# Attention on two pairs of heads at a time, with 512 moving columns

## The edit

Two neighbouring pairs of heads are worked on together. Keys and values of both come from matmuls of 512 moving columns; the query tiles are 512, 482 and 256 tokens; the summed matrix takes two matmuls per pair and chunk, in which the moving operand holds the high and the low part of the values side by side (260 columns in the first attention, 256 in the second). The weights of keys and values have four slots and the query's have a place of their own. At the end of an attention the result tiles of the last two pairs are interleaved with four units of the output projection, where there were three (two in the second attention). The gated MLP takes the new query tiles too. The core of the diff:

```diff
-NT = 3
-TW = 418
-TM = NT * TW
+CUTS = (0, 512, 994, N)
+NT = len(CUTS) - 1
+TM = N
...
-            for j in J:
-                for t in range(1, NT):
-                    if j and QB + t == DEN[0]:
-                        e.wait_ge(*at_out[j - 1, 0])
-                    query(j, t)
-                e.wait_ge(*low[V][j])
-                e.wait_ge(*low[K][j])
-                if j:
-                    e.wait_ge(*at_out[j - 1, 2])
-                for c in range(TC):
...
-                    for a, b in ((xh, w.lo), (xl, w.hi), (xh, w.hi)):
-                        for k in range(KC):
-                            m = e.matmul(bank[KVB + c % 3][0:r, 0:W2], a[:, k, tok],
-                                         b[:, K:V + 1, k * P:(k + 1) * P], start=n == 0, stop=n == 3 * KC - 1)
...
-                    for n, (a, b) in enumerate(((kvl, kvh), (kvh, kvl), (kvh, kvh))):
-                        m = e.matmul(bank[6][:, 0:KW], a[0:r, c, 0:P], b[0:r, c],
-                                     start=c == 0 and n == 0, stop=c == TC - 1 and n == 2)
...
+            def keys(j, c):
+                n, o = chunk_nth[j, c], bank[c % 2][0:rows_of(c)]
...
+                cut = lambda w, k: w[:, :, k * P:(k + 1) * P]
+                for k in range(KC):
+                    e.matmul(o, xl[:, k, tokens(c)], cut(wh, k), start=k == 0, stop=False)
+                for k in range(KC):
+                    e.matmul(o, xh[:, k, tokens(c)], cut(wh, k), start=False, stop=False)
+                if c == 0:
+                    e.wait_ge(*low[2 * j + 1, V])
+                for k in range(KC):
+                    m = e.matmul(o, xh[:, k, tokens(c)], cut(wl, k), start=False, stop=k == KC - 1)
...
+            def gather(j, c):
...
+                for q in range(2):
+                    o = bank[4 + q][:, 0:2 * (KW - P)] if softly else bank[4 + q][:, 0:W2]
+                    for h in (1, 0):
+                        m = e.matmul(o, kv[0:r, h, s, q, 0:P], kv[0:r, :, s, q, P:KW if softly else W2],
+                                     start=c == 0 and h == 1, stop=c == TC - 1 and h == 0)
...
+            for j in J:
+                a, b = 2 * j, 2 * j + 1
+                for t in T:
+                    if t or j:
+                        query(a, t)
+                    if j:
+                        attend(a - 1, t)
+                for c in C:
+                    keys(j, c)
+                    if c >= 2:
+                        gather(j, c - 2)
+                gather(j, TC - 2)
+                query(b, 0)
+                gather(j, TC - 1)
+                query(b, 1)
+                attend(a, 0)
+                attend(a, 1)
+                query(b, 2)
+                attend(a, 2)
+            attend(B, 0)
+            begin_out(0)
+            begin_out(1)
+            attend(B, 1)
+            begin_out(2)
+            begin_out(3)
+            attend(B, 2)
```

More of the change, by code:

```diff
@@ L149, in blocks, with __init__, make_hi, make_lo @@
         return cut(self.hi), cut(self.lo)
+class Query:
+    def __init__(self, raw, place):
+        self.raw, self.hi, self.lo = raw[:, 0], *place
+    def make_hi(self, e):
+        return e.activation(self.hi, self.raw, ACT.Copy)
+    def make_lo(self, e):
+        return e.tensor_tensor(self.lo, self.raw, self.hi.bitcast(F32), ALU.subtract)
+    def begin(self, e, ps, xh, xl):
+        cut = lambda w: [w[:, k * P:(k + 1) * P] for k in range(KC)]
+        return product(e, ps[:, 3, 0:width(0)], (cut(self.hi), cut(self.lo)), parts(xh, xl, 0))
 def product(e, out, w, x):
@@ L262, with __init__ @@
     signals = {}
[L264 to L267, removed]
+    def __init__(self, p, units, width, raw, slots, ahead, kept, made=0, more=None):
+        there = kept.shape[2] * D // width
+        own = p.sb("w", [P, 2, units - there, width], F32R) if units > there else None
+        old = [kept[:, h].rearrange("p s (h n) -> p (s h) n", n=width) for h in range(2)]
         self.hi, self.lo = ([old[h][:, u] if u < there else own[:, h, u - there] for u in range(units)] for h in range(2))
@@ L353, in sort_and_embed @@
         first = Ahead(p, raw.rearrange("p s (h n) -> p (s h) n", n=NH), U, "first")
[L354 to L357, removed]
+        w = Resident(p, KC, NH, first.raw, KC, first, kept)
+        ahead, query = Ahead(p, raw, [2, 0, 1, 3]), Query(raw, place)
+        q_high, q_low, begun = (p.raises(n_, ["q"]) for n_ in ("q_high", "q_low", "begun"))
         xb, xn = flat(xb), room.take([P, 2, D], F32)
@@ L435, in _ @@
                 if c == 9:
-                    for s in (1, 2):
+                    for s in (1, 2, 3):
                         e.wait_ge(*gathered[6 + s])
@@ L456, in _ @@
             e.wait_ge(*offs["offs"])
-            e.wait_ge(*fill["fill"])
+            e.wait_ge(*fill.last())
         @block.gpsimd
@@ L502, in add @@
                     e.wait_ge(*picked[i])
-                a = e.matmul(part, eye[0:EP, 0:EP], flat(loc[0:EP, i % LR, 3 * j:3 * j + 3]),
+                a = e.matmul(part, eye[0:EP, 0:EP], flat(loc(i)[0:EP, 3 * j:3 * j + 3]),
                              start=m == 0, stop=m == len(groups) - 1)
@@ L1384, in _, with attention @@
                 e.tensor_copy(counted, cacc[:, 0:NBUCK * TP]).then_inc(counts.sem)
[L1387 to L1392, removed]
+def attention(nc, tag, xh, xl, at, w_dram, bq_dram, bkv_dram, softly, raw, first, then, xr, xr_free, kept, ps, begun, place, onto, beside=None, taken=(), room=None):
+    PAIRS, SLOTS, RING = KC, 4, 3
+    W2, KW = 2 * P, 2 * P + 2
+    K, V, Q = 0, 1, 2
+    MADE = range(4)
@@ L1393, in attention @@
     with Phase(nc, tag) as p:
         p.take(*first.loaded, *taken, begun)
[L1395 to L1399, removed]
+        J, C, T = range(PAIRS // 2), range(TC), range(NT)
+        A, B = PAIRS - 2, PAIRS - 1
+        made = [(0, K), (0, V), (1, K), (1, V), (1, Q)]
+        for j in J[1:]:
+            a, b = 2 * j, 2 * j + 1
+            made += [(a, K), (a, V), (b, K), (a, Q), (b, V), (b, Q)]
@@ L1400, in attention @@
+        line = [(0, Q)] + made
+        nth = {u: n for n, u in enumerate(line)}
+        chunks = [(j, c) for j in J for c in C]
+        tiles = [(q, t) for q in range(PAIRS) for t in T]
+        outs = tiles[:-2 * NT] + [(A, 0), (A, 1), (B, 0), (A, 2), (B, 1), (B, 2)]
+        chunk_nth, tile_nth, out_nth = ({u: n for n, u in enumerate(o)} for o in (chunks, tiles, outs))
         ld, consts = p.raises("ld", ["bq"], 16), p.raises("consts", [("mask", 0), ("mask", 1), "kv"])
         bld = p.raises("bld", J, 16)
-        loaded = [p.raises(f"loaded{s}", J[1:], 16) for s in range(3)]
@@ L1403, in attention @@
[L1403 to L1409, removed]
+        loaded = [p.raises(f"loaded{s}", line[SLOTS + s::SLOTS], 16) for s in range(SLOTS)]
@@ L1410, in attention @@
+        arrived = lambda u: first.loaded[nth[u]][u[0] * 3 + u[1]] if nth[u] < SLOTS else loaded[nth[u] % SLOTS][u]
+        high, low = p.raises("high", made), p.raises("low", made)
+        q_done, at_done = p.raises("q_done", tiles[1:]), p.raises("at_done", tiles)
+        q_raw, q_exp, q_map, q_high, q_low = (p.raises(n, tiles) for n in ("q_raw", "q_exp", "q_map", "q_high", "q_low"))
+        kv_done, m_used = p.raises("kv_done", chunks), p.raises("m_used", chunks)
         kv_raw, kv_exp, kv_map = (p.raises(n, chunks) for n in ("kv_raw", "kv_exp", "kv_map"))
@@ L1428, in attention @@
         bank = [ps[:, b] for b in range(8)]
-        NUM, DEN = (7, 0, 2), (5, 1, 6)
-        KVB, QB = 0, 3
-        MADE = range(3)
+        q_bank = lambda q, t: bank[3 - tile_nth[q, t] % 2][:, 0:width(t)]
+        wh, wl = kept[:, 0], kept[:, 1]
         ar, oh, ol, out_bank = onto
-        pairs_in, at_high, at_low = p.raises("pairs_in", ["pairs"], 16), *(p.raises(n, ["pairs", "last"]) for n in ("at_high", "at_low"))
+        pairs_in, at_high, at_low = p.raises("pairs_in", ["pairs"], 16), *(
+            p.raises(n, ["pairs", "six", "last"]) for n in ("at_high", "at_low"))
@@ L1434, in attention, with num_den @@
         o_high, o_low = p.raises("o_high", MADE), p.raises("o_low", MADE)
-        more = Ahead(p, raw, range(4, 7), "more")
-        part = slice(0, PAIRS - 1)
+        ahead, more = Ahead(p, raw, MADE), Ahead(p, raw, range(4, KC), "more")
+        out = Weights(raw, kept)
+        part = slice(0, A)
         MW = W2 if softly else P
+        assert width(2) * 2 <= 512
         block = p.block()
+        def num_den(q, t):
+            if t == 2:
+                b = bank[0 if q % 2 == 0 else 1 if q == B else 7]
+                return b[:, 0:width(t)], b[:, width(t):2 * width(t)]
+            n, d = ((7, 6), (4 if softly else 6, 5))[t]
+            return bank[n][:, 0:width(t)], bank[d][:, 0:width(t)]
@@ L1440, in _, with kv_slot, held, load @@
+        def kv_slot(u):
+            return 2 * (u[0] % 2) + u[1]
+        def held(w, u):
+            return place[w] if u[1] == Q else kept[:, w, kv_slot(u)]
         @block.sync
         def _(e):
```

(200 more changed lines are left out.)

519 lines of the change are left out of this document (242 added, 277 removed).

## The program it belongs to

```python
# layer 0, 16 heads of 64
q = _feature_map(hidden_states @ Wq.T + bq)      # elu(x) + 1
k = _feature_map(hidden_states @ Wk.T + bk)
v = hidden_states @ Wv.T + bv
KV = jnp.einsum('bhsd,bhsm->bhmd', k, v)
Z = 1.0 / (jnp.einsum('bhsd,bhd->bhs', q, k.sum(axis=2)) + 1e-06)
attn = jnp.einsum('bhsd,bhmd,bhs->bshm', q, KV, Z)
return attn.reshape(bsz, tgt_len, EMBED_DIM) @ Wo.T + bo
# layer 1
q = jax.nn.relu((x @ q_w.T + q_b).reshape(b, s, H, HD))
k = jax.nn.relu((x @ k_w.T + k_b).reshape(b, s, H, HD))
v = (x @ v_w.T + v_b).reshape(b, s, H, HD)
kv = jnp.einsum('bshd,bshe->bhde', k, v)
out = jnp.einsum('bqhd,bhde->bqhe', q, kv).reshape(b, s, D)
return out @ o_w.T + o_b
```

## Where the time went without the edit

| what | value |
|---|---|
| the profiled execution, first to last instruction (span) | 2384.0 us |
| median of the timed runs | 2386.88 us |
| TensorE matmul busy | 2223.8 us, 93% of the span |
| VectorE busy | 1569.4 us, 66% |
| ScalarE busy | 993.6 us, 42% |
| TensorE in 130 to 300 us (first attention) | 167.08 of 170 us |
| TensorE in 300 to 500 us (first attention) | 196.24 of 200 us |
| TensorE in 540 to 600 us (projection and graph counts) | 49.63 of 60 us, granted clock 0.86 |
| TensorE in 1800 to 2000 us (second attention) | 200.00 of 200 us |
| VectorE in 300 to 500 us, in 1800 to 2000 us | 127.12 us, 73.58 us |

### One profiled run, no edit

One profiled execution on the slowest core, in us unless ns is written; L12 is line 12 of the kernel. 1 busy time (PEld: TensorE's weight loads), 2 busy tenths in 40 slices (PEclk: granted clock), 3 DMA queues, 4 the chain that ended last, 5 costly groups with the idle time before them and its releaser, 6 DMA issues. The chain is left out here.

```text
span 2384.0 us, 33666 instructions
## 1 busy us (share of the span) xinstructions
PE 2223.8 (93%) x12602; PEld 1960.8 (82%) x12602; DVE 1569.4 (66%) x2603; ACT 993.6 (42%) x1551; POOL 255.9 (11%) x258
## 2 busy tenths in 40 slices
PE   7999999997978999976999999969999999989998
PEld 5799999986856778775888888857799999978897
DVE  8756666678858888867999999966733333345422
ACT  4132322227735554426888888840122222221120
POOL 0067773000000000020000000011000000000000
PEclk9999999998988999968999999979999999999999
DMA  5432221114448545164554644155311111134224
GB/s 185 151 92 49 55 43 41 34 61 155 148 138 316 225 178 221 47 234 158 196 195 172 221 180 171 45 165 173 108 61 57 49 40 63 65 102 143 74 85 146
DMA packets 114541, 300.35 MB, mean 126 GB/s; under 512 B 18818, under 2 KB 45562, under 8 KB 114374
## 3 DMA queue, kind: packets, MB, share of 16 engines
q1 hardware_dynamic: 103494, 276.68, 33.4%
q0 software_dynamic: 10880, 21.48, 3.3%
HBM read 295.37 MB, written 124.20 MB: 176 GB/s over the span
## 5 line engine op out<-in xcount | busy, mean ns | idle before, releaser
L1516 PE MATMUL ps<-kept,xh 128*128 128x256 f32 (+1 forms) x2560 | 331.7, 281 | 6.7 <-DVE xr L1703 6.7
L1516 PEld LDWEIGHTS ps<-kept,xh 128*128 128x128 f32 (+1 forms) x2560 | 314.2, 186 | 9.0 <-issue 8.9
L2504 DVE TENSOR_TENSOR ex_wl<-exlast,ex_wh 128x1024 fp32r<-128x1024 f32 x216 | 252.6, 1219 | 8.7 <-ACT ex_wh L2571 8.0
L157 PE MATMUL ps<-xh,kept 128*128 128x418 f32 x1056 | 218.9, 354 | 7.3 <-PEq L73 6.2
L2571 ACT ACTIVATE ex_wh<-exlast 128x1024 fp32r<-128x1024 f32 x216 | 218.0, 1058 | 17.0 <-PE ex_py L2536 7.7
L157 PEld LDWEIGHTS ps<-xh,kept 128*128 128x128 f32 x1056 | 197.5, 189 | 11.7 <-issue 7.1
L1252 POOL DMA_INDIRECT scratch_slots<-pay,idx x160 | 199.0, 1244 | 58.9 <-issue 58.9
L1516 PE MATMUL ps<-kept,xl 128*128 128x256 f32 (+1 forms) x1280 | 177.3, 281 | 0.0
L1516 PEld LDWEIGHTS ps<-kept,xl 128*128 128x128 f32 (+1 forms) x1280 | 162.6, 186 | 0.0
L1904 PE MATMUL gl_bank<-gl_gh,gl_al 125*125 125x512 f32 x385 | 152.9, 397 | 9.6 <-DVE gl_al L2119 9.6
L1906 PE MATMUL gl_bank<-gl_gh,gl_ah 125*125 125x512 f32 x385 | 152.5, 396 | 0.0
(11 more groups left out here) (479 smaller groups left out, 4710.3 us busy)
## 6 DMA issues: line engine op xcount, KB each, us to landing
exlast<-in_experts SPq DMA_DIRECT2D x216, 512.0 KB
exfirst<-in_experts SPq DMA_DIRECT2D x112, 512.0 KB, 5.4
scratch_seats<-raw SPq DMA_DIRECT2D x95, 512.0 KB
raw<-in_qkv SPq DMA_DIRECT2D x48, 512.0 KB, 4.5
xr<-scratch_res SPq DMA_DIRECT2D x27, 512.0 KB, 4.2
xr<-scratch_seats SPq DMA_DIRECT2D x27, 512.0 KB, 3.6
scratch_res<-xr SPq DMA_DIRECT2D x25, 512.0 KB, 3.9
scratch_at<-xr SPq DMA_DIRECT2D x48, 209.0 KB
```

The costliest lines, as they stand in the source:

```text
L157: i = e.matmul(out, a, b, start=n == 0, stop=n == len(terms) - 1)
L1516: m = e.matmul(bank[KVB + c % 3][0:r, 0:W2], a[:, k, tok], b[:, K:V + 1, k * P:(k + 1) * P], start=n == 0, stop=n == 3 * KC - 1)
L2504: return e.tensor_tensor(wl[:, n % RING], raw[unit[1]], wh[:, n % RING].bitcast(F32), ALU.subtract)
```

## Expected

TensorE was taken to bound both attentions. Width 15, summed matrix 19 and query tiles 7 us made about 41 us; with 6 us of waits, 2387 - 47 = 2340 us, range 2320 to 2362 us.

## Timing with the edit

The edit saved 0.88% of the run time.

The changed kernel took 2364.12 us (median of four runs, 2363.39 to 2366.49) against 2386.66 us for the kernel before beside it: a ratio of 0.9912 with a 95% interval of 0.9898 to 0.9926. It is faster by 22.5 us, where 47 us were forecast, and the time lies just above the forecast's range. The profiled execution has a span of 2361.7 us.

The account below looks back on a forecast made before the run.

Parts of the forecast that it names:

- TensorE bounds both attentions: Both attentions: TensorE busy 196 of 200 us mid-first and always in the second, so each removed matmul slot shortens the kernel.
- 19 us for the summed matrix: Both attentions: a third of a pair's 30 summed-matrix matmuls goes, 1.2 us for each of 16 pairs, 19 us.
- a chain in front of TensorE at each seam: Slower case: TensorE waits for six weight units' splits at six seams, 82 us, ending near 2420 us; slower given 0.04.
- The waits: Mainly first attention: waits for evictions and projection weights shrink, against new waits at inner seams; net gain 6 us.
- 6 of the 12.3 us for the projection's weights: First attention's projection: four interleaved units come before it, so 6 of TensorE's 12.3 us wait for split weights goes.
- some 6 us new: New waits: query weights have one place, so their split costs about 1 us in six inner seams, plus some for denominators.
- The width of keys and values: Keys and values: 1920 merged matmuls at 0.225 to 0.23 us replace two of 256 columns (0.235 us), 10 to 19, say 15 us.
- The query tiles: Attentions and MLP: tiles of 512, 482 and 256 columns cost about 0.56 instead of 0.573 us, times 24 in 22 units, 7 us.

## Afterwards

### Why the prediction was right in its direction and wrong in its size

The main cause of the 22.5 us is the summed matrix: two matmuls per pair and chunk instead of three, 160 fewer of 0.12 us each on a TensorE that is full. With three of them put back and everything else left changed, the kernel took 2383.33 us, 0.9994 of the time before: the whole gain was gone. The other parts together, wide matmuls and new tiles against new waits, came out at nothing: what the width gave, some 8 us, was lost again elsewhere. The second attention shows it best. With the two matmuls alone put into the kernel before, a pair took 46.18 us there; with the whole change it took 46.16 us.

Right:

- That TensorE bounds both attentions and that a removed matmul comes off the end. The forecast of 19 us for the summed matrix was met by 19.6 us. It needed the new order, though: with the two matmuls alone in the old kernel only 8.8 us came. In its trace the second attention gained 8.5 us and the first 3.2 us, because there the sums follow straight behind the last keys and wait for the split of the last chunks. The forecast didn't see this, and in that it was lucky.
- That the weights of six units wouldn't be a chain in front of TensorE at each seam (82 us, the way in which it would have been slower). A double pair has one stop for weights, 0.94 us in the second attention and 0.59 us in the first, 4.6 us over the six seams where the forecast had 6.

Wrong, in order of size:

- The waits. The forecast counted a net gain of 6 us: 6.7 us of evictions gone, 6 of the 12.3 us for the projection's weights gone, some 6 us new. From 110 to 560 us TensorE waited 24.0 us before, and 25.1 us after up to the first graph count (the sum of its waits there). The step that failed is "four units now come before it and are interleaved; I count 6 of those": with four units of the output projection instead of three set among the last result tiles, half of TensorE's wait for the projection's weights was to go. The wait for the weights fell by 2.4 us only, and in front of it came 3.47 and 3.50 us, for the low part of the last queries and for the projection's left operand. Both stand behind reciprocals on VectorE, 3.35 us for 512 columns. When one pair is worked on at a time, the last pair's 8.3 us of reciprocals lie behind the last keys, and those of the pair before it are done by 490 us, under the last pair's queries and ahead of its keys. With two pairs at a time both lie there, 16.5 us. Leaving both pairs' reciprocals out made the first attention 8.2 us shorter, and leaving out those of the first of the two alone 7.3 us. (The whole kernel came to 2351.55 and 2361.56 us, but the later stages work on other values there.) TensorE also ran at its lower level, 1.2 GHz, behind these stops: twelve matmuls took 5.49 us instead of 2.91 us. That doesn't explain the shortfall, since before the change twelve took 5.41 us behind the wait for the weights. The start of the first attention adds 3.0 us to the time, 2.9 of them in the 25.1 us of waits (18.75 instead of 15.73 us from the first query matmul to the first of the keys): two banks hold the query tiles instead of three and the third waits for ScalarE.
- The width of keys and values, forecast at 15 us. With keys and values alone cut back to 256 columns the kernel was 8.8 us slower. The mis-sized term is the price of 512 columns: it was taken from the experts, 0.225 to 0.23 us, and is 0.2321 us here; twice 0.118 us is 0.236 us. The forecast rested on a difference of two nearly equal numbers, one of them from another stage. The Trainium skill, page "TensorE: Matmul & The Clock Gate", section "Back-to-back issue gap", gives N / 2.4 + 2.5 ns as the gap of an isolated matmul of N columns at the higher clock; an estimate from it is 2.5 ns saved per merged matmul, 4.8 us in all. The trace has the same order, about 4 ns and 8 us. That section of the Trainium skill adds that for wide matmuls in a stream, each with its weight load, the formula counts too much; here matmuls of 256 and 512 columns cost 9 and 16 ns more than it gives (118 and 232 ns).
- The query tiles, forecast at 7 us: 0.568 us against 0.573 us, times 24 and 22 units, is 3 us. The price of 482 columns was a guess (0.215) and is 0.220 us; the 512 was again too cheap.

Removed matmuls and widths thus gave about 20 + 8 + 3 = 31 us by these prices, and some 8 us were lost, where 41 us and a further gain of 6 us had been counted. Of those 8 us the waits of the first attention account for 1.1 us, on balance, and the stops for the query's weights in the second for 2.8 us; the rest is not traced to a cause. Stages that the change doesn't alter differ by up to 5 us between profiles, so the parts don't add up more closely than that. Such a stage, the graph's and experts' part, is 1.8 us longer after the change (1177.4 and 1179.2 us). The MLP to the end is 3.3 us shorter, of which its query tiles are about 1 us; the rest was not followed.

### What to carry to other kernels

On a full matmul engine count the instructions that go, and price a merged one with its own shape in its own stage; where the time is nearly proportional to columns, merging two narrow ones is worth a few nanoseconds each, and sharing one pass between two products (high and low part side by side) is worth a whole matmul. Doubling the unit of work doubles what lies behind the last one: look at the end of the stage, on the engine that finishes the results, before counting on its waits to go. And a short block in front of a dependent operand may have been covering a wait: spread it before shortening it, or part of the saving turns into that wait.

### What the runs showed of the hardware that was not expected

- A reciprocal on VectorE took 3.35 us for 128 x 512 float32 values where a product of the same size took 0.69 us, 4.9 times as long. The Trainium skill, page "VectorE: DVE Perf Modes", section "First, the fixed hardware budget", says that it is an iterative divide with a repeat count of 8; that fits the trace, which gives the size.
- Matmuls of the same 512 columns started 0.225 to 0.23 us apart in the experts, 0.230 us apart in the queries (one stretch of columns) and 0.2321 us apart in keys and values (four stretches of 128 from separate slots). What makes the difference was not tried.
